# Casts of probabilities on ScalarE, parts of the first layer's attention on ScalarE and GpSimd, a new order of the passes, and all weights loaded at the start

### What does this kernel compute?

```python
h = relu(layernorm(x))                                  # layer 0
Wh = h @ W; s_i = Wh @ a1; s_j = Wh @ a2
e = where(adj > 0, leaky(s_i[:, :, None] + s_j[:, None, :]), -9e15)
x = x + leaky(einsum('bij,bjf->bif', softmax(e, axis=1), Wh))
h = relu(layernorm(x))                                  # layer 1: 8 heads of 64
q, k, v = h @ Wq + bq, h @ Wk + bk, h @ Wv + bv
attn = softmax(where(adj > 0, q @ k^T / 8, -1e9), axis=-1)
x = x + relu((attn @ v) @ Wo + bo)
```

### What does the change do?

- The head of the probabilities is written by ScalarE (activation Copy) and not by VectorE.
- The first layer's probabilities p0 are scaled in place by ScalarE and split by GpSimd (cast, subtract); before, VectorE did scale and split in two instructions for each half.
- The order of steps of every engine is laid anew, PJ_ORDER with it. A graph takes one pass less: both products AT0 and AT1 stand together at the head of a pass, WO0 and WO1 together near its end, and K1 is moved to the pass after Q0, K0 and Q1.
- Wk, Wv and Wo have space of their own for loading (in `h1t` and `pt`), so all weights are loaded without waiting for a split; x of graph 0 is loaded first, the biases and the adjacency of graph 0 after the weights.

```diff
-PJ_ORDER = (("WO1", 6), ("AT1", 3), ("V0", 4), ("V1", 4), ("S", 2), ("WH0", 2), ("ZT", 2), ("WH1", 2), ("Q0", 3),
-            ("K0", 3), ("Q1", 3), ("K1", 3), ("AT0", 2), ("WO0", 5))
-PASSES_BEHIND = 6
+PJ_ORDER = (("AT0", 3), ("AT1", 3), ("V0", 4), ("K1", 4), ("S", 2), ("WH0", 2), ("WH1", 2), ("V1", 4), ("ZT", 2),
+            ("Q0", 3), ("K0", 3), ("Q1", 3), ("WO0", 5), ("WO1", 5))
+PASSES_BEHIND = 5
...
-        w_raw = {"gat": raw_exp, "q": raw_scores, "k": raw_exp, "v": raw_scores, "o": raw_exp}
+        w_raw = {"gat": p_exp[:].rearrange("p b j n -> p (b j n)"), "q": scores_neg[:].rearrange("p b j n -> p (b j n)"),
+                 "k": h1t[:].rearrange("p b t r c q -> p (b t r c q)").bitcast(F32),
+                 "v": pt[:, 0:2].rearrange("p b t j k q -> p (b t j k q)").bitcast(F32),
+                 "o": pt[:, 2:4].rearrange("p b t j k q -> p (b t j k q)").bitcast(F32)}
...
# GpSimd
+            def p0_head(g):
+                pool.wait_ge(p0_done, g + 1)
+                need_product(pool, "AT1", g - 2)
+                pool.tensor_copy(p0_hi[g % 2][:], p0[:]).then_inc(p0_hi_done, 1)
+
+            def p0_remainder(g):
+                pool.wait_ge(p0_hi_done, g + 1)
+                pool.tensor_tensor(p0_lo[g % 2][:], p0[:], p0_hi[g % 2][:], ALU.subtract).then_inc(p0_lo_done, 1)
...
# ScalarE
+            def p0_scaled(g):
+                act.wait_ge(z_scale_done, g + 1)
+                for jt in range(RT):
+                    last = act.activation(p0[:, jt, :], p0[:, jt, :], ACT.Identity, scale=z_inv16[:, jt:jt + 1])
+                last.then_inc(p0_done, 1)
...
+            def p_head(g, u):
+                k = 4 * g + u
+                act.wait_ge(exp_done, 2 * (k + 1))
+                if k >= 2:
+                    act.wait_ge(pt_landed[(k - 2) % 4], 16 * ((k - 2) // 4 + 1))
+                act.activation(p_parts[k % 2][:, 0, :], p_exp[:, k % 2, :, :].rearrange("p j n -> p (j n)"),
+                               ACT.Copy).then_inc(p_hi_done, 1)
...
# VectorE: p0_head, p0_remainder and p_head removed
```

More of the change, by code:

```diff
@@ L117, in build @@
         x1 = [sb(f"x1_{i}", [P, RT, D], F32) for i in range(3)]
-        h1t = [sb(f"h1t{i}", [P, 2, RT, KC, P], F16) for i in range(2)]
+        h1t = sb("h1t", [P, 2, 2, RT, KC, P], F16)
         q_hi = [sb(f"q_hi{i}", [P, KC, N], F16) for i in range(2)]
@@ L133, in build @@
         p_parts = [sb(f"p_parts{i}", [P, 2, 4 * N], F16) for i in range(2)]
-        pt = [sb(f"pt{u}", [P, 2, 4, RT, P], F16) for u in range(NH // 2)]
+        pt = sb("pt", [P, NH // 2, 2, 4, RT, P], F16)
         o_n = sb("o_n", [P, RT, D], F32)
@@ L138, in build @@
         y_out = sb("y_out", [P, RT, D], F32)
-        raw_exp = p_exp[:].rearrange("p b j n -> p (b j n)").rearrange("p (c n) -> p c n", c=KC)
-        raw_scores = scores_neg[:].rearrange("p b j n -> p (b j n)").rearrange("p (c n) -> p c n", c=KC)
-        w_raw = {"gat": raw_exp, "q": raw_scores, "k": raw_exp, "v": raw_scores, "o": raw_exp}
+        w_raw = {"gat": p_exp[:].rearrange("p b j n -> p (b j n)"), "q": scores_neg[:].rearrange("p b j n -> p (b j n)"),
+                 "k": h1t[:].rearrange("p b t r c q -> p (b t r c q)").bitcast(F32),
+                 "v": pt[:, 0:2].rearrange("p b t j k q -> p (b t j k q)").bitcast(F32),
+                 "o": pt[:, 2:4].rearrange("p b t j k q -> p (b t j k q)").bitcast(F32)}
+        w_raw = {m: w_raw[m].rearrange("p (c n) -> p c n", c=KC) for m in names}
         a_rows, wa_prod = o_n, y_out
@@ L183, in build @@
         z_scale_done = sem("z_scale_done")
+        p0_done = sem("p0_done")
         p0_hi_done = sem("p0_hi_done")
@@ L235, in load_weight @@
                 sp.dma_start(w_raw[m], w_dram[m].rearrange("(c p) n -> p c n", p=P)).then_inc(w_loaded[m], 16)
-            def load_late_weight(m, n_split):
-                sp.wait_ge(w_lo_done, n_split)
-                load_weight(m)
             def transpose_h0(g):
@@ L251, in transpose_h1 @@
                     need_product(sp, step, g - 2)
-                sp.dma_start_transpose(h1t[g % 2][:].rearrange("p t r c q -> p (t r c) q"),
+                if g < 2:
+                    sp.wait_ge(w_lo_done, 3)
+                sp.dma_start_transpose(h1t[:, g % 2].rearrange("p t r c q -> p (t r c) q"),
                                        h_parts[1][:].rearrange("p t n -> p (t n)")).then_inc(h1t_landed[g % 2], 16)
@@ L258, in transpose_p @@
                 need(sp, pv_done, k - 3)
-                sp.dma_start_transpose(pt[u][:].rearrange("p t j k q -> p (t j k) q"),
+                if g == 0:
+                    sp.wait_ge(w_lo_done, 5)
+                sp.dma_start_transpose(pt[:, u].rearrange("p t j k q -> p (t j k) q"),
                                        p_parts[k % 2][:].rearrange("p t n -> p (t n)")).then_inc(pt_landed[u], 16)
@@ L271, in store_y, with load_attention, load_biases @@
                 sp.dma_start(out_rows[g], y_out[:]).then_inc(y_stored, 16)
-            def load_constants():
+            def load_attention():
+                load_weight("gat")
                 a_bcast = a_gat.rearrange("(s d) one -> one s d", s=2).to_broadcast([P, 2, D])
-                load_weight("gat")
                 sp.dma_start(a_rows[:], a_bcast).then_inc(a_loaded, 16)
-                load_weight("q")
+            def load_biases():
                 with nc.allow_non_contiguous_dma(reason="three bias vectors, once"):
@@ L283, in body @@
             def body(i):
[L284 to L296, removed]
+                if live(i - 5):
+                    transpose_o(i - 5)
                 if live(i - 4):
                     transpose_p(i - 4, 1)
[L299 to L303, removed]
                     transpose_p(i - 4, 2)
@@ L307, in body @@
                     transpose_h0(i - 1)
-                if i == 2:
-                    load_late_weight("o", 3)
+                if live(i):
+                    load_x(i)
+                if i == 0:
+                    load_attention()
+                    load_weight("q")
+                if i == 1:
+                    load_weight("k")
+                    load_weight("v")
+                    load_weight("o")
+                    load_biases()
+                if live(i - 1):
+                    load_adj(i - 1)
+                if live(i - 5):
+                    store_y(i - 5)
+                if live(i - 3):
+                    transpose_p(i - 3, 0)
+                if live(i - 2):
+                    transpose_h1(i - 2)
             for i in range(B + PASSES_BEHIND):
@@ L376, in body @@
                     h_remainder(1, i - 3)
+                if live(i - 5):
+                    o_head(i - 5)
                 if live(i - 1):
                     norm_factors(0, i - 1)
+                if live(i - 5):
+                    o_remainder(i - 5)
                 if live(i - 4):
                     p_remainder(i - 4, 1)
-                if live(i - 5):
-                    o_head(i - 5)
-                    o_remainder(i - 5)
+                    p_remainder(i - 4, 2)
+                if live(i - 2):
+                    p0_head(i - 2)
+                    p0_remainder(i - 2)
                 if live(i - 4):
-                    p_remainder(i - 4, 2)
                     p_remainder(i - 4, 3)
@@ L451, in mix_rows @@
                     need_evicted(pe, f"WH{s}", g)
-                pe.wait_ge(p0_lo_done, 2 * (g + 1))
+                pe.wait_ge(p0_lo_done, g + 1)
                 dst = take_pj(f"AT{r}", g)
@@ L464, in project_v @@
                     pe.wait_ge(w_lo_done, 4)
-                rows_times_weight(f"V{r}", g, r, h1t[g % 2], "v")
+                rows_times_weight(f"V{r}", g, r, h1t[:, g % 2], "v")
             def project_qk(g, m, half):
@@ L471, in project_qk @@
                     pe.wait_ge(w_lo_done, names.index(m) + 1)
-                dst, t = take_pj(step, g), h1t[g % 2]
+                dst, t = take_pj(step, g), h1t[:, g % 2]
                 for c2 in range(2):
@@ L505, in probs_times_v @@
                     for r in range(RT):
-                        last = split_product(o_ps[:, r, h], [(pt[u][:, 0, 2 * j + r, jt, :], pt[u][:, 1, 2 * j + r, jt, :],
+                        last = split_product(o_ps[:, r, h], [(pt[:, u, 0, 2 * j + r, jt, :], pt[:, u, 1, 2 * j + r, jt, :],
                                                               vh[:, jt, h], vl[:, jt, h]) for jt in range(RT)])
@@ L521, in body @@
             def body(i):
-                if live(i - 6):
-                    project_o(i - 6, 1)
                 if live(i - 3):
+                    mix_rows(i - 3, 0)
                     mix_rows(i - 3, 1)
@@ L527, in body @@
                     project_v(i - 4, 0)
-                    scores(i - 4, 2)
+                    project_qk(i - 4, "k", 1)
+                if i == 4:
+                    sum_out_bias()
                 if live(i - 5):
                     probs_times_v(i - 5, 1)
+                    probs_times_v(i - 5, 2)
```

(153 more changed lines are left out.)

### What does the profiler show before the change?

One profiled execution on the slowest core, in us unless ns is written; L12 is line 12 of the kernel. 1 busy time (PEld: TensorE's weight loads), 2 busy tenths in 40 slices (PEclk: granted clock), 3 DMA queues, 4 the chain that ended last, 5 costly groups with the idle time before them and its releaser, 6 DMA issues.

```text
span 2457.1 us, 61676 instructions
## 1 busy us (share of the span) xinstructions
PE 2340.2 (95%) x22540; PEld 1492.6 (61%) x22540; DVE 1892.2 (77%) x5595; ACT 1281.2 (52%) x3720; POOL 1502.5 (61%) x1033
## 2 busy tenths in 40 slices
PE   3999999999999999999999999999999999999986
PEld 1666566666666665665665665665666666666653
DVE  5678788788788787787787787787887787887854
ACT  3555555555555555555555555555555555555542
POOL 3566666666665665665665665666666666666652
PEclk8999999999999999999999999999999999999998
DMA  5466776676776766666766667666767767767754
GB/s 167 93 136 126 146 138 126 142 138 127 142 138 125 145 136 130 136 138 137 131 139 141 130 134 144 132 130 143 137 126 143 140 127 141 140 124 143 135 110 96
DMA packets 988875, 328.81 MB, mean 134 GB/s; under 512 B 936608, under 2 KB 952992, under 8 KB 988576
## 3 DMA queue, kind: packets, MB, share of 16 engines
q1 hardware_dynamic: 988576, 324.87, 66.2%
HBM read 56.37 MB, written 33.55 MB: 37 GB/s over the span
## 4 chain that ended last, share of the span: by engine, by line
PE 55%; DVE 18%; issue 10%; POOL 7%; ACT 6%; DMA 2%; SPq 0%; POOLq 0%; ACTq 0%; DVEq 0%
PE pj L401 17%; PE pj L403 16%; PE pj L402 16%; PE lg L490 4%; DVE p_lo L775 3%; POOL x L340 3%; DVE p_parts L810 3%; POOL rstd L320 3%; ACT wh_hi L585 3%; DVE q_lo L784 2%; DVE stats L732 2%; DVE y_out L827 2%; DVE y_out L832 2%; DVE p_hi L771 2%; DVE v_lo L719 2%
## 5 line engine op out<-in xcount | busy, mean ns | idle before, releaser
L345 POOL TENSOR_TENSOR p_parts<-p_exp,p_parts 128x1024 f16<-128x1024 f32 x256 | 556.2, 2173 | 65.2 <-DVE p_parts L810 65.2
L638 ACT ACTIVATE p_exp<-scores_neg,negmax 128x256 f32<-128x256 f32 x1024 | 509.8, 502 | 7.7 <-DVE negmax L800 7.3
L320 POOL TENSOR_TENSOR rstd<-var_eps,neg_half 128x2 f32<-128x2 f32 x128 | 120.6, 942 | 438.4 <-DVE var_eps L742 438.4
L340 POOL TENSOR_TENSOR x<-mixed,x_in 128x512 f32<-128x512 f32 x128 | 160.6, 1275 | 372.1 <-DVE y_out L832 366.5
L800 DVE CUSTOM_DVE_ANT_0 scores_neg<-lg,mask 128x256 f32<-128x256 f32 x1024 | 382.0, 419 | 0.8 <-issue 0.7
L401 PE MATMUL pj<-h1t,w_hi_q 128*128 128x256 f16 x1024 | 279.6, 273 | 14.2 <-DVE q_lo L784 12.2
L334 POOL TENSOR_TENSOR h_parts<-hn,h_parts 128x1024 f16<-128x1024 f32 x128 | 276.7, 2162 | 10.2
L403 PE MATMUL pj<-h1t,w_lo_q 128*128 128x256 f16 x1024 | 279.6, 273 | 0.0
L402 PE MATMUL pj<-h1t,w_hi_q 128*128 128x256 f16 x1024 | 279.6, 273 | 0.0
L403 PE MATMUL pj<-h1t,w_lo_k 128*128 128x256 f16 x1024 | 279.1, 273 | 0.0
L402 PE MATMUL pj<-h1t,w_hi_k 128*128 128x256 f16 x1024 | 279.1, 273 | 0.0
(11 more groups left out here) (121 smaller groups left out, 6732.7 us busy)
## 6 DMA issues: line engine op xcount, KB each, us to landing
x_in<-in_x_dram SPq DMA_DIRECT2D x64, 512.0 KB, 4.4
out_dram<-y_out SPq DMA_DIRECT2D x64, 512.0 KB, 5.3
adj_in<-in_adj_dram SPq DMA_DIRECT2D x64, 256.0 KB, 4.1
pt<-p_parts SPq DMA_TRANSPOSE x256, 4.4
p_exp<-in_L_gnn_W_dram SPq DMA_DIRECT2D x1, 1024.0 KB, 7.9
scores_neg<-in_L_gnn_Wq_dram SPq DMA_DIRECT2D x1, 1024.0 KB, 11.3
h0t<-h_parts SPq DMA_TRANSPOSE x64, 4.7
p_exp<-in_L_gnn_Wk_dram SPq DMA_DIRECT2D x1, 1024.0 KB, 5.4
```

The lines of the kernel that those rows point to most:

```text
L320: pool.tensor_tensor(rstd[ln][:], var_eps[ln][:], neg_half[:], ALU.pow).then_inc(rstd_done[ln], 1)
L340: pool.tensor_tensor(x1[g % 3][:, r, :], mixed[:, r, :], x_in[g % 2][:, r, :], ALU.add).then_inc(x1_done, 1)
L345: pool.tensor_tensor(p_parts[k % 2][:, 1, :], p_exp[:, k % 2, :, :].rearrange("p j n -> p (j n)"), p_parts[k % 2][:, 0, :], ALU.subtract). ...
L638: last = act.activation(p_exp[:, k % 2, s, :], scores_neg[:, k % 2, s, :], ACT.Exp, bias=negmax[:, k % 2, s:s + 1], scale=-1.0, accum_out= ...
```

### How long did it take before?

| | before |
|---|---|
| time, median of three runs | 2459.02 us |
| the profiled execution, own time | 2458.91 us |
| its span in the profile | 2457.1 us |
| TensorE (PE) busy | 2340.2 us, 95% |
| VectorE (DVE) busy | 1892.2 us, 77% |
| GpSimd (POOL) busy | 1502.5 us, 61% |
| ScalarE (ACT) busy | 1281.2 us, 52% |

### What happened to the run time?

The edit saved 2.5% of the run time.

The changed kernel takes 2397.67 us (median of four runs, 2394.32 to 2400.54) against 2459.2 us before (median of four): a ratio of 0.975 (95% interval 0.9733 to 0.9767), 61.5 us less. The prediction was 2432 us with a range of 2405 to 2464.

The account below looks back on a forecast made before the run. The prediction took TensorE to bound the middle of the kernel. From 2459 us it took 18 us off the middle and 9 us off the start: 2459 - 18 - 9 = 2432 us, range 2405 to 2464.

Parts of the forecast that it names:

- That TensorE bounds the middle and the other engines stay well below it: 110 to 1210 us: TensorE busy 1075.17 of 1100 us; ScalarE would reach about 1600 of 2450, GpSimd gain about 100 us.
- The rival: Steady part: 1 us ScalarE casts ahead of evictions twice per graph add 0.5 us each, ending about 2481 us; slower: 0.18.
- Nothing done on the other engines can give back more than these 49 us: Steady middle: TensorE's named waits sum to 48.8 us over 2,220 us, 0.8 us per graph, the most that could be regained.
- Some 0.4 to 0.6 us per graph should stay: Steady part: this much waiting remains around Q0 and Q1, as only about 1.4 us of work separates V1 from Q0.
- The other half of the estimate: Steady part, before Q1: K0 alone still stands between Q0 and Q1; counted within the 0.4 to 0.6 us left per graph.
- The 18 us that the forecast took off: Steady middle: saving expected as most of the v_lo wait goes and z_e waits may go by the new order.
- 9 us off at the start: Start: the late load of Wo, 6.38 us, and its cast, 1.92 us, go with all weights in their own buffers.
- the drain, called unchanged: End of the kernel: the drain was to keep its length.

### Why the time fell by 61 us, and why the prediction was too small

**The main cause.** The steady part is bound by TensorE, and before the change TensorE lost 1.22 us per graph (read in one graph of the middle) in three places where ScalarE and VectorE were a few tenths of a microsecond late: before WH0 (0.55 us), before the first probs_times_v (0.27 us) and before Q1 (0.40 us). After it only 0.19 us are lost, before Q0. A graph in the full passes takes 36.14 us for 37.15: 59.4 us less over 59 graphs. With 7.0 us from the passes at either end of them, the time from the first to the last Q product fell by 66.4 us; 8.0 us were lost before and behind it.

Either half of the change does this alone. The new order and new loads with all the old work on VectorE took 2395.84 us; the old order and old loads with both moves took 2396.16 us; the same with nothing but the casts moved took 2395.4 us; all of it together takes 2397.67 us. The ranges of the four overlap. The halves do not add up, because both take away the same three waits, and what is then left is nearly TensorE's matmuls end to end: 36.14 us per graph in the new order, with the moves or without, and 35.95 us in most graphs of the old order with only the casts moved (mean 36.09).

**That TensorE bounds the middle and the other engines stay well below it: right.** ScalarE got 328 us more, GpSimd 113 us, and nothing of it shows in the time. The rival, that 1 us casts on ScalarE in front of evictions would make each graph 0.5 us longer (2481 us), did not come true: the kernel with the new order takes the same time with the casts on either engine (2396.94 us with them on VectorE).

**"Nothing done on the other engines can give back more than these 49 us": wrong.** The 49 us were the sum of TensorE's named waits from 110 to 2330 us. One of them was read wrongly: the wait named z_e was not for ScalarE to empty a bank of the product buffer, but for o_n, in which VectorE reads out the sums of the graph before. The cap itself failed on what a named wait counts. A named wait counts from the end of the last matmul's record. That end lies 0.16 us after the moment in which the next matmul would have started in a stream: 64-column matmuls are recorded with 0.19 us and start 0.03 us apart, 256-column ones with 0.27 us and 0.11. So each of some 165 waits cost up to 0.16 us more than its row says, and the 59 full passes, 2191.6 us of that stretch, gave 59.4 us. The Trainium skill, TensorE: Matmul & The Clock Gate, section "Step-by-step: what each phase is for", says that the drain of one matmul overlaps the filling for the next, so that back-to-back matmuls are closer than their latency; this trace agrees, with 0.27 us of record, whose end the profile models, and 0.11 us from start to start.

**"Some 0.4 to 0.6 us per graph should stay": wrong, and the largest miss.** The place was named rightly: V1 is followed only by the Z logits and one score group before Q0, and there the one remaining wait is. But it is 0.19 us, 12 us over 63 graphs where the forecast left some 31 us. The other half of the estimate, a wait of Q1 for Q0's bank with only K0 between, did not come: K0 takes 2.6 us, and once VectorE is free when ScalarE's head is done, the bank is empty 2.0 us after K0's first matmul. Before the change the remainder of Q0 had stood behind a p0 remainder of 1.56 us, a p0 head of 1.12 us and a cast of 0.68 us in VectorE's queue. The time of an eviction was taken from a kernel in which it queued. The 18 us that the forecast took off thus stand against 66.4 us.

**"9 us off at the start": wrong, none of it came.** In these profiles the first Q starts at 67.4 us for 60.5; over five kernels with the new order and loads it starts at 63.8 to 67.4 us, over three with the old ones at 60.2 to 62.3 us. Some of that is made up while the kernel fills: the first Q of the third graph starts at 128.5 us for 126.2. The late load of Wo, 6.38 us of the chain, did go. Its cast did not: it still stands in the chain with 1.80 us (w_hi_o), and other pieces have taken the load's place. In the changed kernel (chain that ended last, 0 to 110 us, start and length):

```profile
17.71 1.10 SPq L284
18.85 3.08 SPq L284
21.97 2.88 SPq L284
24.89 1.22 SPq L285
26.16 4.74 DMA adj_in<-in_adj_dram
...
42.74 1.80 ACT w_hi_o L680
...
48.95 7.30 POOL rstd L324
```

The adjacency of the first graph, which was loaded first of all before, now waits behind the issuing of the bias loads, 8.3 us, and lands at 30.9 us. And the three weight remainders on VectorE (48.99 to 55.68 us) hold up a GpSimd instruction of 2 elements per partition for 7.3 us in the middle of the first layer norm. With these three made one pass earlier the small instruction took 0.71 us, but the same hold-up fell on GpSimd's two residual additions, 6.48 for 2.50 us, and the time was 2397.27 us, the same. What the place of the adjacency's load is worth was not tried.

So the step that failed is the 18 us for the middle, with its cap of 49 us: 66.4 us were measured from the first to the last Q, 59.4 of them in the full passes, 48 us more than forecast. The start missed by 16 us the other way (+6.9 for -9), and the drain, called unchanged, took 1.1 us longer. That makes 31 us too much in the profiled execution, the slowest of the four at 2400.54 us; the median came out 34 us below the forecast, and below its range.

### What carries over to other kernels?

Where the busiest engine is a pipelined one, measure a wait as the distance from start to start less the usual distance, and not as the idle time between records; here the second gave 0.81 and the first 1.22 us per graph. Short waits on an engine that is nearly full are removed by whatever makes the others a little earlier, so two remedies for them are rivals and not terms of a sum: try the smaller one alone before building both. A start-up chain does not shrink by the piece that is taken out of it; follow what takes its place.

### What did the runs show of the hardware?

A small GpSimd instruction that starts together with a row of VectorE instructions can be held up by all of them: rstd, 0.70 us in the median, took 7.29 us beside three VectorE remainders that ran back to back for 6.7 us, each with two inputs in SBUF. In the three kernels that put the moved work back on VectorE in the new order it took 7.29 us as well, and with the remainders moved away 0.70. The same goes the other way: y_out, with two SBUF inputs, has a mean of 1048 ns in the changed kernel, where 60 of the 128 run beside a GpSimd subtraction, and 692 ns before. Two inputs do not seem to be needed for it: mask, which reads a single tile, took 1473 ns in the median of the 62 times that it ran beside a GpSimd subtraction, and 427 ns the one time that it ran alone. The Trainium skill, SBUF — State Buffer, section "Who interferes with whom", says that a VectorE instruction with two SBUF inputs and a GpSimd instruction that reads SBUF shut each other out, and that the second to issue blocks until the first finishes. The traces agree in kind: a y_out at 1225.61 us took 1.45 us while a GpSimd subtraction ran from 1224.39 to 1226.52, and its neighbour at 1228.20 with GpSimd idle took 0.69. But rstd was recorded as starting 0.04 us ahead of the first of the three and did not end until 0.56 us after the last; why it did not come in between them is not shown. None of this decided the result: with the slow remainders of 1102 ns and 1417 ns left in place, the old order with the casts moved reached the same 2395.4 us.
